# Attention in a fused two-layer kernel: V products of 512 query columns on column groups split by key tile

## The chip, the cores and the metric

The kernel runs on one core of a Trainium2 chip. The metric is the device time of one execution in microseconds. The kernel before was timed three times: 6048.47, 6043.59 and 6033.14 us, median 6043.59. One further execution was profiled.

## The reference, cut to what matters

The model has two layers over x of shape (4, 2048, 256). The change touches only the attention of the second layer. It has 4 batches of 16 heads, 64 heads in all, each with 2048 queries, 2048 keys and a head width of 16:

```python
q = (x @ Wq.T + bq).reshape(Bb, Nn, H, hd).transpose(0, 2, 1, 3)   # k, v alike
a1 = softmax(einsum('bhnd,bhmd->bhnm', q1, k1) * hd ** -0.5)       # heads 0..7
x1 = einsum('bhnm,bhmd->bhnd', a1, v1)
a2 = softmax(einsum('bhnd,bhmd->bhnm', q2, k2) * hd ** -0.5)       # heads 8..15
x2 = einsum('bhnm,bhmd->bhnd', a2, v2)
out = concatenate([x1 - lv * x2, x2], axis=-1) @ Wp.T + bp
```

What must come out of the changed part, for each head, is a sum over 2048 keys of exp(score) times v for 16 columns, and the sum of exp(score) itself, by which it is divided.

## The kernel before, in words

The program first runs the first layer and the projections, then the expert network, then `attend` (the attention of all heads), then a short output stage. In the profiled execution `attend` takes the stretch from about 2,905 us to 5,892 us.

`attend` writes out one block for each engine by hand. The order of the work on each engine is the order of its program, and semaphores tie the engines together. A **step** is one half (1,024 queries, `QB`) of one head, so there are 128 steps. The loops of PE, ACT and SP hold 8 steps (4 heads), that of DVE 2. A step has eight **slots** (`SLOTS_A`); one slot covers two key tiles of 128 keys. In each slot PE's program (`step`, L1382) does, in this order:

- three of the slot's four score products (`score`, L1341 to L1347): keys of one tile against 512 queries, in bf16, 98 rows deep, into one of three PSUM banks;
- in slot 1 a small transposition (`turn`, L1335) and in slot 3 the `normalise` of the step before (L1357);
- two `peak` pairs (L1327 to L1333) for the next step: two bf16 products of 64 rows each, side by side, into a ring of two double banks. DVE takes their maximum over 1,024 values (`peak`, L1455), which becomes the softmax offset;
- the fourth score product;
- `values` (L1349) of the slot before: the V products.

ACT evaluates the exponential of each score bank (L1438) into the tile `E`, which holds four slots of two key tiles of 1,024 queries in f32. Once a step, in slot 1, it copies the finished V sums from PSUM to the tile `osb` (`copy_out`, L1426 to L1429).

`values` multiplies the 128 x 32 block of `vst` for one key tile (16 columns of V, a column of ones, 15 columns of zeros) by `E`. The output has 32 rows, so the array is used as four column groups of 32 columns; group q writes rows 32q to 32q+31 of one PSUM bank, `O`, and takes the q-th range of `QG` = 256 queries. For each of the two key tiles there are four products, one for each group:

```python
for kk in range(2):
    for q in range(4):
        mm = pe.matmul(O[32 * q:32 * q + 32, :], m.vst[:, par, 2 * sl + kk, :], m.E[:, sl % 4, kk, bass.ts(q, QG)],
                       start=(sl == 0 and kk == 0), stop=(sl == SLOTS_A - 1 and kk == 1), skip_group_check=True)
```

All operands are f32. The profile shows two passes, each with its weight load (LDWEIGHTS) and MATMUL, for every f32 product here, so a call of `values` is 8 products and 16 MATMULs. An f32 transposition is one pass.

`normalise` on PE turns `osb` (128 x 256) with two transpositions of 128 x 128 into a ring buffer, so that queries stand on partitions. DVE's `normalise` (L1472) then takes the reciprocal of the sums (L1478) and multiplies (L1480) into the result tile `A`; that multiplication frees the ring buffer, for which PE's second `peak` pair of slot 3 waits.

SP issues the loads of q, k and v two heads ahead and writes the softmax offsets into the q tile. POOL combines the experts' output during the first part of `attend` (`combine_experts`).

Of the kernel before, what the change touches and what calls it, by code (L numbers as in the profile page):

```python
# [6 lines left out]
F32 = mybir.dt.float32  # L7
# [3 lines left out]
ALU = mybir.AluOpType  # L11
# [3 lines left out]
P = 128  # L15
# [17 lines left out]
H1, HD = 16, 16  # L33
# [1157 lines left out]
LAMBDA_INIT = 0.8  # L1191
HEADS = B * H1
STACK = 6 * HD
QB, QG = 1024, 256
KT = L // P
FT = 4

# [34 lines left out]
def attend(nc, io, m):  # L1232

    with ExitStack() as ctx:
        s = stage_sems(nc, ctx, "att", "init loaded v_loaded v_free score ex av o_copy o2 ring ring_free mpart mfin mneg mhi mlo mrow rec")
        ring, S, O = [m.pair[0], m.pair[1]], [m.bank[4], m.bank[5], m.bank[6]], m.bank[7][:, 0:QG]
        SLOTS_A, CHUNKS = KT // 2, 2 * KT
        NRING = 2 * SLOTS_A + 2
# [15 lines left out]
        with nc.Block() as block:  # L1254
# [70 lines left out]
            @block.tensor  # L1325
            def _(pe):
                def peak(i, kh, buf, n, wait):  # L1327

                    pe.wait_ge(s.ring_free, wait)
                    pe.matmul(ring[n % 2][:, 0, :], m.qs[0:64, buf, bass.ts(i, P)], m.ks[0:64, buf, bass.ts(2 * kh, BANK)],  # L1330
                              start=True, stop=True)
                    pe.matmul(ring[n % 2][:, 1, :], m.qb[64:P, buf, bass.ts(i, P)], m.kb[64:P, buf, bass.ts(kh, BANK)],  # L1332
                              start=True, stop=True).then_inc(s.ring, 1)  # L1333

                def turn(n, wait, mf):  # L1335

                    pe.wait_ge(s.mfin, mf)
                    pe.wait_ge(s.ring_free, wait)
                    pe.transpose(ring[n % 2][0:8, 0, 0:P], m.mx[:], m.ident[:]).then_inc(s.ring, 1)

                def score(l, u, t, j, half):  # L1341

                    kt, hf = l // 2, l % 2
                    pe.wait_ge(s.ex, CHUNKS * t + l + 1 - chunks_back(u, l) + EX0)
                    pe.matmul(S[chunk_bank(u, l)], m.ks[0:STACK + 2, j, bass.ts(kt, P)],  # L1345
                              m.qs[0:STACK + 2, j, half * QB + hf * BANK:half * QB + (hf + 1) * BANK],
                              start=True, stop=True).then_inc(s.score, 1)  # L1347

                def values(sl, par):  # L1349

                    for kk in range(2):
                        for q in range(4):
                            mm = pe.matmul(O[32 * q:32 * q + 32, :], m.vst[:, par, 2 * sl + kk, :], m.E[:, sl % 4, kk, bass.ts(q, QG)],  # L1353
                                           start=(sl == 0 and kk == 0), stop=(sl == SLOTS_A - 1 and kk == 1), skip_group_check=True)
                    mm.then_inc(s.av, 1)

                def normalise(n, wait, t1):  # L1357

                    pe.wait_ge(s.o_copy, t1)
                    pe.wait_ge(s.ring_free, wait)  # L1360
                    for i in range(2):
                        mm = pe.transpose(ring[n % 2][:, 0, bass.ts(i, P)], m.osb[:, bass.ts(i, P)], m.ident[:])
                    mm.then_inc(s.ring, 1)

                pe.wait_ge(s.init, 4)
                pe.wait_ge(s.loaded, LOAD)
                n = 0
                for half in range(2):
                    for i in range(8):
                        for kh in range(2):  # L1370
                            peak(8 * half + i, kh, 0, n, n + 1)
                            n += 1
                    if half == 0:
                        turn(n, n + 1, 1)
                        n += 1
                assert n == PRO

                for q in range(4):
                    pe.matmul(O[32 * q:32 * q + 32, :], m.vst[:, 1, q, :], m.E[:, 3, 0, bass.ts(q, QG)],
                              start=True, stop=True, skip_group_check=True)  # L1380

                def step(h, t, j, half):  # L1382

                    u, local = 2 * j + half, 0
                    nxt = (j + 1) % 4

                    def w():
                        return PRO + NRING * t + local + 1
                    pe.wait_ge(s.mrow, 32 * (t + 1))
                    if half == 0:  # L1390
                        pe.wait_ge(s.loaded, LOAD * (h + 2))
                        pe.wait_ge(s.v_loaded, 16 * (h + 1))
                    for sl in range(SLOTS_A):
                        for c in range(3):
                            score(4 * sl + c, u, t, j, half)
                        if sl == TURN_AT:
                            turn(PRO + local, w(), t + 2)
                            local += 1
                        if sl == NORM_AT:
                            normalise(PRO + local, w(), t + 1)  # L1400
                            local += 1
                        for kh in range(2):
                            peak(8 * half + sl, kh, nxt, PRO + local, w())
                            local += 1
                        score(4 * sl + 3, u, t, j, half)

                        pe.wait_ge(s.ex, CHUNKS * t + 4 * sl + EX0)
                        if sl == 1:
                            pe.wait_ge(s.o_copy, t + 1)
                        values((sl - 1) % SLOTS_A, (j if half or sl else j + 1) % 2)  # L1410
                    assert local == NRING

                with pe.Fori(0, HEADS // 4) as g:
                    for j in range(4):
                        for half in range(2):
                            step(4 * g + j, 8 * g + 2 * j + half, j, half)
                t = 2 * HEADS
                pe.wait_ge(s.ex, CHUNKS * t + EX0)
                values(SLOTS_A - 1, (HEADS - 1) % 2)
                normalise(PRO, PRO + NRING * t + 1, t + 1)  # L1420

# [24 lines left out]

            @block.vector
            def _(dve):
                dve.sem_inc(s.ring_free, RF0)
                dve.sem_inc(s.av, AV0)  # L1450
                dve.sem_inc(s.o2, 1)
# [20 lines left out]
                def normalise(slot, half, t, n, ready):  # L1472
                    dve.wait_ge(s.ring, ready)
                    dve.sem_inc(s.o2, 1)
                    o = ring[n % 2][:, 0, 0:2 * P]

                    dve.wait_ge(s.ring_free, ready - 1 + RF0)
                    dve.reciprocal(m.rec, o.rearrange("p (i c) -> p i c", c=32)[:, :, HD:HD + 1]).then_inc(s.rec, 1)  # L1478
                    dve.wait_ge(s.rec, t + 1)
                    dve.tensor_tensor(m.A[:, bass.ds(slot, 1), 8 * half:8 * half + 8, :].rearrange("p o (g b) d -> p (o b) g d", b=2),  # L1480
                                      o.rearrange("p (b g c) -> p b g c", b=2, c=32)[:, :, :, 0:HD],
                                      m.rec.rearrange("p (b g) o -> p b g o", b=2).to_broadcast([P, 2, 4, HD]), ALU.mult).then_inc(s.ring_free, 1)

                n = 0
                for half in range(2):
# [117 lines left out]
def build_attention(nc, io):  # L1603
    with ExitStack() as ctx:
        t = {}

        def sb(name, shape, dt=F32, c=ctx):
            t[name] = c.enter_context(nc.sbuf_tensor("at_" + name, shape, dt))[:]
# [6 lines left out]
        m = named(**t)  # L1615
        with ExitStack() as c2:
            sb("lam", [P, 4, P], F32, c2); sb("lsum", [P, 6, 8], F32, c2); sb("lm", [P, 2], F32, c2)
            m = named(**t)
            s = stage_sems(nc, c2, "at_load", "w_in prod sum low ex diff mean")
# [37 lines left out]
        m = named(**t)  # L1657
        with ExitStack() as c2:
            sb("E", [P, 4, 2, QB], F32, c2)
            sb("qs", [P, 4, L], BF16, c2); sb("qb", [P, 4, L], BF16, c2)  # L1660
            sb("ks", [P, 4, L], BF16, c2); sb("kb", [P, 4, L // 2], BF16, c2)
            sb("vst", [P, 2, KT, 32], F32, c2)
            sb("osb", [P, QG], F32, c2)
            sb("mpart", [P, 16], F32, c2); sb("mx", [P, 8], F32, c2); sb("mneg", [8, P], F32, c2)
            sb("mrow", [8, 2, P], BF16, c2); sb("rec", [P, 8, 1], F32, c2)
            sb("y", [P, 2, FT, D], F32, c2); sb("fsum", [P, FT, D], F32, c2); sb("gidx", [P, 2, TILES], U32, c2); sb("gate", [P, 2, TILES], F32, c2)
            sb("gate_in", [P, 2, TILES], F32, c2); sb("units", [P, 2, TILES], F32, c2)
            for n in ("looked_up", "gate_ready", "moved", "gated", "summed"):
                t[n] = c2.enter_context(nc.semaphore(n))
            m = named(**t)  # L1670
            attend(nc, io, m)
# [70 lines left out]
```

## Time and profile before

| what | value |
|---|---|
| median of three runs | 6043.59 us (6033.14 to 6048.47) |
| profiled execution, its own time | 6045.45 us |
| its span | 6044.0 us |
| what lies around the span | 1.45 us |
| PE busy | 5114.4 us, 85% of the span |
| DVE busy | 4314.5 us, 71% |
| ACT busy | 3431.0 us, 57% |
| POOL busy | 1430.3 us, 24% |
| mean granted TensorE clock | 0.940 |

A busy share is an average over stages with different limits, and MATMULs overlap on PE, so that a busy PE need not be a PE at its limit. What bounds a stage is read from its own stretch of the timeline: which engine's work follows without a gap, and what the others wait for there.

### The profile page before, as it was taken

To read this page: it belongs to the slowest core of one execution; us is meant where nothing else is said; L and a number is where in the kernel's file an instruction comes from. 1 tells how busy PE (TensorE), PEld (TensorE's weight loads), DVE (VectorE), ACT (ScalarE), POOL (GpSimd) and SP (SyncE) were. 2 spreads that over 40 slices of the span, in tenths; PEclk is the share of its full clock that TensorE was granted. 3 is DMA by queue.
4 is the path that set the end of the run, shared out by engine and by line. 5 is a ranking of instruction groups with operands and counts; after the bars stand their busy time and mean duration, and the time that the engine had idled before them with its cause. 6 is when DMAs were issued, how large, how long until landed. Compare 5 with 4: busy or idle time off the path is not lost. (4 is left out here: it accounts for less than half of the span.)

```text
span 6044.0 us, 100922 instructions
## 1 busy us (share of the span) xinstructions
PE 5114.4 (85%) x32123; PEld 2161.5 (36%) x32123; DVE 4314.5 (71%) x5419; ACT 3431.0 (57%) x5923; POOL 1430.3 (24%) x885
## 2 busy tenths in 40 slices
PE   5775775766664999997899999999999999999995
PEld 3232233223222666664233333333333333333334
DVE  5984994995893111112888888888888888888884
ACT  5763663764661111111577777777777777777772
POOL 2843852872772000001760000000000000000004
PEclk8996997997896999998899999999999999999998
DMA  3203002002003112112331111111111111111114
GB/s 112 86 28 98 0 15 84 28 7 82 23 1 126 53 60 70 60 60 71 104 101 41 33 31 28 28 31 34 28 28 28 36 29 28 28 35 29 28 28 167
DMA packets 351511, 300.27 MB, mean 50 GB/s; under 512 B 169184, under 2 KB 320992, under 8 KB 350432
## 3 DMA queue, kind: packets, MB, share of 16 engines
q1 hardware_dynamic: 336192, 251.90, 14.6%
q0 software_dynamic: 14848, 42.09, 2.2%
q8 instruction: 295, 4.83, 0.3%
q14 instruction: 176, 1.44, 0.1%
HBM read 175.78 MB, written 117.57 MB: 49 GB/s over the span
## 5 line engine op out<-in xcount | busy, mean ns | idle before, releaser
L1455 DVE TENSOR_REDUCE at_mpart<-at_ps 128x1 f32<-128x1024 f32 x2080 | 2445.0, 1217 | 302.7 <-PE at_ps L1332 285.3
L1438 ACT ACTIVATE at_E<-at_ps 128x512 f32<-128x512 f32 x4096 | 2149.6, 603 | 883.4 <-PE at_ps L1345 883.3
L1345 PE MATMUL at_ps<-at_qs,at_ks 98*128 98x512 bf16 x4096 | 1256.3, 389 | 47.9 <-issue 46.6
L1353 PE MATMUL at_ps<-at_E,at_vst 128*32 128x256 f32 x16400 | 1109.9, 389 | 0.0
L1330 PE MATMUL at_ps<-at_ks,at_qs 64*128 64x512 bf16 x2080 | 701.3, 391 | 170.7 <-DVE at_A L1480 79.7
L1332 PE MATMUL at_ps<-at_kb,at_qb 64*128 64x512 bf16 x2080 | 701.3, 391 | 0.0
L1555 POOL TENSOR_TENSOR at_f<-at_f,at_sig 128x1024 f32<-128x1024 f32 x16 | 37.1, 2346 | 2751.2 <-ACT at_sig L1585 2751.2
L1345 PEld LDWEIGHTS at_ps<-at_qs,at_ks 98*128 98x128 bf16 x4096 | 317.4, 97 | 869.6 <-ACT at_E L1438 603.9
L843 POOL TENSOR_TENSOR l_work<-l_work 128x1024 f32<-128x1024 f32 x256 | 604.4, 2361 | 79.0 <-DVE l_work L852 70.4
L739 PE MATMUL l_ps<-l_bc,l_sel 96*128 96x512 bf16 x1024 | 313.3, 395 | 328.4 <-DVE l_work L852 126.7
L1353 PEld LDWEIGHTS at_ps<-at_E,at_vst 128*32 128x32 f32 x16400 | 430.7, 110 | 416.2 <-ACT at_E L1438 186.0
L1087 PE MATMUL ff_ps<-ff_xt,ff_w 128*128 128x512 f32 x1280 | 557.8, 594 | 0.8 <-ACT ff_xt L1133 0.8
L777 PE MATMUL l_ps<-l_work,l_ident 128*128 128x512 f32 x1024 | 490.3, 601 | 5.1 <-DVE l_work L873 5.1
L1140 ACT ACTIVATE ff_g<-ff_ps 128x512 f32<-128x512 f32 x160 | 95.6, 598 | 682.4 <-PE ff_ps L1087 682.4
L1155 DVE TENSOR_TENSOR ff_ht<-ff_g,ff_ps 128x512 f32<-128x512 f32 x160 | 110.1, 688 | 486.6 <-ACT ff_g L1140 486.6
L1330 PEld LDWEIGHTS at_ps<-at_ks,at_qs 64*128 64x128 bf16 x2080 | 181.9, 93 | 752.7 <-issue 333.8
L801 ACT ACTIVATE l_ps<-l_lnd,l_adec 128x1024 f32<-128x1024 f32 x256 | 286.1, 1117 | 240.9 <-DVE l_work L865 240.4
L837 POOL TENSOR_TENSOR l_work<-l_u,l_work 128x512 f32<-128x512 f32 x256 | 324.6, 1268 | 395.8 <-ACT l_work L788 395.6
L1087 PEld LDWEIGHTS ff_ps<-ff_xt,ff_w 128*128 128x128 f32 x1280 | 243.8, 191 | 291.3 <-issue 288.3
L873 DVE TENSOR_TENSOR l_work<-l_work,l_ps 128x1024 f32<-128x1024 f32 x256 | 312.7, 1221 | 0.3
L865 DVE TENSOR_TENSOR_SCAN l_work<-l_ps,l_carry,l_work 128x1024 f32<-128x1024 f32 x128 | 301.2, 2353 | 7.3 <-issue 7.3
L865 DVE TENSOR_TENSOR_SCAN l_work<-l_ps,l_work 128x1024 f32<-128x1024 f32 x128 | 293.0, 2289 | 16.3 <-ACT l_ps L801 10.3
(199 smaller groups left out, 4651.2 us busy)
## 6 DMA issues: line engine op xcount, KB each, us to landing
at_ks<-kp SPq DMA_DIRECT2D x396, 64.0 KB
ff_xin<-xd SPq DMA_DIRECT2D x41, 512.0 KB, 4.4
xd<-l_zero SPq DMA_DIRECT2D x4, 5120.0 KB, 33.6
yd<-ff_yout SPq DMA_DIRECT2D x40, 512.0 KB, 3.2
at_qs<-qp SPq DMA_DIRECT2D x132, 128.0 KB
at_qb<-qp SPq DMA_DIRECT2D x132, 128.0 KB
qp<-l_work SPq DMA_DIRECT2D x96, 128.0 KB
kp<-l_work SPq DMA_DIRECT2D x96, 128.0 KB
```

The costliest lines, as they stand in the source:

```text
L739: mm = pe.matmul(dst[:, q, :], m.sel[:, bass.ts(row, P)], m.bc3[:, t0 + BANK * q:t0 + BANK * (q + 1)], start=True, stop=True)
L777: mm = pe.matmul(y[:, q, :], m.ident[:], hc[i % 2][:, bass.ts(q, BANK)], start=False, stop=True, skip_group_check=True)
L837: pool.tensor_tensor(w[i % 2][:, HI], m.u[:, k, t0 + BANK:t0 + HALF], Bs[i % 2], ALU.mult).then_inc(s.wb, 1)
L843: pool.tensor_tensor(bx[i % 2], w[i % 2], inv[i % 2], ALU.mult).then_inc(s.bx, 1)
L865: dve.tensor_tensor_scan(h[i % 2], flat(pdec), bx[i % 2], m.carry[:, k, n:n + 1] if t0 else 0.0, ALU.mult, ALU.add).then_inc(s.h, 1)
L1087: mm = pe.matmul(HID[mt % 2][:, half, :], m.w1[:, e, k, col:col + P], m.xt[:, c % 2, k, :], start=(k == 0), stop=(k == KD - 1))
L1330: pe.matmul(ring[n % 2][:, 0, :], m.qs[0:64, buf, bass.ts(i, P)], m.ks[0:64, buf, bass.ts(2 * kh, BANK)], start=True, stop=True)
L1332: pe.matmul(ring[n % 2][:, 1, :], m.qb[64:P, buf, bass.ts(i, P)], m.kb[64:P, buf, bass.ts(kh, BANK)], start=True, stop=True).then_inc(s.ri ...
L1345: pe.matmul(S[chunk_bank(u, l)], m.ks[0:STACK + 2, j, bass.ts(kt, P)], m.qs[0:STACK + 2, j, half * QB + hf * BANK:half * QB + (hf + 1) * B ...
L1353: mm = pe.matmul(O[32 * q:32 * q + 32, :], m.vst[:, par, 2 * sl + kk, :], m.E[:, sl % 4, kk, bass.ts(q, QG)], start=(sl == 0 and kk == 0), ...
L1438: act.activation(m.E[:, sl % 4, c // 2, bass.ts(c % 2, BANK)], S[chunk_bank(u, l)], ACT.Exp, scale=SCALE).then_inc(s.ex, 1)
L1455: dve.tensor_reduce(m.mpart[:, job:job + 1], ring[n % 2].rearrange("p a b -> p (a b)"), AX_X, ALU.max).then_inc(s.ring_free, 1)
```

## The change

A product of `values` now takes 512 queries (`QG` = 512). The four column groups hold two ranges of 512 queries for each of the two key tiles of a slot: group 2*kk + r takes key tile kk and query range r. A call of `values` is 4 products, 8 MATMULs in two passes each. Groups q and q + 2 hold partial sums for the same queries, over different key tiles. They are added when `osb` is turned: in place of two transpositions there are four f32 products of a 128 x 128 block of `osb` with `selsum`, a 128 x 64 matrix that has a one in rows p and p + 64 of column p. `O` fills its PSUM bank and `osb` is 512 wide, so that the copy on ACT is of 128 x 512. DVE makes `selsum` once, and its last multiplication walks the output in another order over the same number of elements.

```diff
-QB, QG = 1024, 256
+QB, QG = 1024, 512
...
                     for kk in range(2):
-                        for q in range(4):
-                            mm = pe.matmul(O[32 * q:32 * q + 32, :], m.vst[:, par, 2 * sl + kk, :], m.E[:, sl % 4, kk, bass.ts(q, QG)],
-                                           start=(sl == 0 and kk == 0), stop=(sl == SLOTS_A - 1 and kk == 1), skip_group_check=True)
+                        for r in range(2):
+                            q = 2 * kk + r
+                            mm = pe.matmul(O[32 * q:32 * q + 32, :], m.vst[:, par, 2 * sl + kk, :], m.E[:, sl % 4, kk, bass.ts(r, QG)],
+                                           start=(sl == 0), stop=(sl == SLOTS_A - 1), skip_group_check=True)
                     mm.then_inc(s.av, 1)
...
                     pe.wait_ge(s.ring_free, wait)
-                    for i in range(2):
-                        mm = pe.transpose(ring[n % 2][:, 0, bass.ts(i, P)], m.osb[:, bass.ts(i, P)], m.ident[:])
+                    for i in range(4):
+                        mm = pe.matmul(ring[n % 2][:, 0, bass.ts(i, 64)], m.osb[:, bass.ts(i, P)], m.selsum[:], start=True, stop=True)
                     mm.then_inc(s.ring, 1)
 
                 pe.wait_ge(s.init, 4)
+                pe.wait_ge(s.sel, 1)
...
                 for q in range(4):
-                    pe.matmul(O[32 * q:32 * q + 32, :], m.vst[:, 1, q, :], m.E[:, 3, 0, bass.ts(q, QG)],
+                    pe.matmul(O[32 * q:32 * q + 32, :], m.vst[:, 1, q, :], m.E[:, 3, 0, bass.ts(q % 2, QG)],
...
             def _(dve):
+                dve.tensor_tensor(m.selsum[:], m.ident[:, 0:64], m.ident[:, 64:P], ALU.add).then_inc(s.sel, 1)
...
-                    dve.tensor_tensor(m.A[:, bass.ds(slot, 1), 8 * half:8 * half + 8, :].rearrange("p o (g b) d -> p (o b) g d", b=2),
-                                      o.rearrange("p (b g c) -> p b g c", b=2, c=32)[:, :, :, 0:HD],
-                                      m.rec.rearrange("p (b g) o -> p b g o", b=2).to_broadcast([P, 2, 4, HD]), ALU.mult).then_inc(s.ring_free, 1)
+                    dve.tensor_tensor(m.A[:, bass.ds(slot, 1), 8 * half:8 * half + 8, :].rearrange("p o (r i) d -> p (o i) r d", r=2),
+                                      o.rearrange("p (i r c) -> p i r c", r=2, c=32)[:, :, :, 0:HD],
+                                      m.rec.rearrange("p (i r) o -> p i r o", r=2).to_broadcast([P, 4, 2, HD]), ALU.mult).then_inc(s.ring_free, 1)
...
-            sb("osb", [P, QG], F32, c2)
+            sb("osb", [P, QG], F32, c2); sb("selsum", [P, 64], F32, c2)
```

## Rows read from the trace of the kernel before

**Rows 1.** The page: the profiled span.

```profile
span 6044.0 us, 100922 instructions
```

**Rows 2.** The 128 steps: length, busy us of PE, PEld, DVE, ACT, POOL, granted clock, DMA.

```profile
2910.00:5892.00 2982.00, 2816.40 (x24902) 978.06 (x24900) 2568.02 (x2808) 2162.47 (x4212) 200.67 (x155) 0.99 0.15 37
```

**Rows 3.** The same stretch by line: busy us, mean ns | idle before, releasers.

```profile
L1455 DVE TENSOR_REDUCE at_mpart<-at_ps 128x1 f32<-128x1024 f32 x2046 | 2406.3, 1217 | 278.7 <-PE at_ps L1332 261.2
...
L1353 PE MATMUL at_ps<-at_E,at_vst 128*32 128x256 f32 x16384 | 1108.3, 388 | 0.0
```

**Rows 4.** The timeline of one ordinary slot: start us, us, engine, line, what.

```profile
4513.02 0.82 PE L1345 MATMUL at_ps<-at_qs,at_ks 98*128 98x512 bf16 x3
...
4513.78 0.39 PE L1330 MATMUL at_ps<-at_ks,at_qs 64*128 64x512 bf16 x1
...
4514.21 2.36 DVE L1455 TENSOR_REDUCE at_mpart<-at_ps 128x1 f32<-128x1024 f32 x2 [0.27 <-PE at_ps L1332]
...
4514.32 0.39 PE L1345 MATMUL at_ps<-at_qs,at_ks 98*128 98x512 bf16 x1
...
4514.64 1.07 PE L1353 MATMUL at_ps<-at_E,at_vst 128*32 128x256 f32 x16
...
4515.64 0.82 PE L1345 MATMUL at_ps<-at_qs,at_ks 98*128 98x512 bf16 x3
```

**Rows 5.** V products (L1353) in flight at the start and end of a call.

```profile
4512.00:4512.20 0.20, 0.18 (x4) 1.00 0.00 0
...
4512.88:4512.90 0.02, 0.02 (x4) 1.00 0.00 0
```

**Rows 6.** f32 products of 256 and 512 columns in the expert stage: runs, then means.

```profile
1977.46 7.07 PE L1098 MATMUL ff_ps<-ff_w,ff_ht 128*128 128x256 f32 x32
1984.37 6.17 PE L1087 MATMUL ff_ps<-ff_xt,ff_w 128*128 128x512 f32 x14
...
L1087 PE MATMUL ff_ps<-ff_xt,ff_w 128*128 128x512 f32 x1248 | 543.9, 594 | 0.8 <-ACT ff_xt L1133 0.8
L1098 PE MATMUL ff_ps<-ff_w,ff_ht 128*128 128x256 f32 x1239 | 273.9, 379 | 0.0
```

**Rows 7.** The timeline of a slot 3, around the normalise of the step before.

```profile
4504.81 0.39 PE L1362 MATMUL at_ps<-at_ident,at_osb 128*128 128x128 f32 x2
...
4505.12 0.39 PE L1330 MATMUL at_ps<-at_ks,at_qs 64*128 64x512 bf16 x1
...
4505.42 0.21 DVE L1478 RECIPROCAL at_rec<-at_ps 128x8 f32<-128x8 f32 x1 [0.52 <-PE at_ps L1362]
...
4505.79 0.29 DVE L1480 TENSOR_TENSOR at_A<-at_ps,at_rec 128x128 f32 x1 [0.16 <-DVE at_rec L1478]
4505.99 2.35 DVE L1455 TENSOR_REDUCE at_mpart<-at_ps 128x1 f32<-128x1024 f32 x2
...
4506.14 0.39 PE L1330 MATMUL at_ps<-at_ks,at_qs 64*128 64x512 bf16 x1 [0.62 <-DVE at_A L1480]
```

**Rows 8.** f32 weight loads of 128 columns behind short products (L213): a run, its durations.

```profile
69.26 0.97 PEld L213 LDWEIGHTS l_ps<-l_wr,l_x0T 128*128 128x128 f32 x8 [1.46 <-ACT l_x0T L571]
...
L213 PEld LDWEIGHTS l_ps<-l_wr,l_x0T x256: 186/333/338, 69.3 to 1407.3; 128*128 128x128 f32 x128
```

**Rows 9.** ACT copies out of PSUM, 512 and 256 columns, by line.

```profile
L788 ACT COPY l_work<-l_ps 128x512 f32<-128x512 f32 x256 | 150.0, 586 | 123.0 <-PE l_ps L739 108.9
...
L1429 ACT COPY at_osb<-at_ps 128x256 f32<-128x256 f32 x129 | 47.2, 366 | 1.2 <-PE at_ps L1353 1.2
```

**Rows 10.** The timeline of a slot 1: the copy, the V products, the exponentials after.

```profile
4521.89 0.37 ACT L1429 COPY at_osb<-at_ps 128x256 f32<-128x256 f32 x1
...
4522.93 1.07 PE L1353 MATMUL at_ps<-at_E,at_vst 128*32 128x256 f32 x16
...
4524.44 2.06 ACT L1438 ACTIVATE at_E<-at_ps 128x512 f32<-128x512 f32 x4 [0.70 <-PE at_ps L1345]
```

**Rows 11.** The timeline where PE's loop of eight steps starts over.

```profile
4589.55 1.46 PE L1345 MATMUL at_ps<-at_qs,at_ks 98*128 98x512 bf16 x3 [3.27 <-issue]
```

More of the change, by code:

```diff
@@ L1234, in attend @@
     with ExitStack() as ctx:
-        s = stage_sems(nc, ctx, "att", "init loaded v_loaded v_free score ex av o_copy o2 ring ring_free mpart mfin mneg mhi mlo mrow rec")
+        s = stage_sems(nc, ctx, "att", "init sel loaded v_loaded v_free score ex av o_copy o2 ring ring_free mpart mfin mneg mhi mlo mrow rec")
         ring, S, O = [m.pair[0], m.pair[1]], [m.bank[4], m.bank[5], m.bank[6]], m.bank[7][:, 0:QG]
```

## The prediction, written before the changed kernel ran

> **What bounds the kernel now.** I read the span first, then the busy table of the 128 steps, the groups by line there, and at last the timeline of single slots. The profiled span is 6044.0 us [rows 1]; the execution took 6045.45 us, 1.86 us over the median of 6043.59, so a sum made against it is lowered by 2 us at the end.
>
> The steps fill 2982 us, in which PE is busy for 2816, DVE for 2568 and ACT for 2162, at a mean granted clock of 0.99 [rows 2]. The busy shares alone don't say which of PE and DVE sets the pace. DVE's maxima take 2406 us of it, and DVE stands idle before them for 261 us waiting for PE's peak products [rows 3]. The ordinary slot shows how: from the first score at 4513.02 to the first score of the next slot at 4515.64 is 2.62 us, and PE's work follows without a gap (a second peak pair stands between the rows shown), while DVE's two maxima take 2.36 us and wait 0.27 us for PE [rows 4]. So **PE bounds the ordinary slot**, with DVE some 10% behind it. Within the slot, the V products hold PE from 4514.64 to 4515.64, 1.00 us.
>
> In slot 3 the order is a chain through both engines: two transpositions, DVE's reciprocal (it waited 0.52 us for them), DVE's multiplication, and then PE's second peak pair, before which PE was idle for 0.62 us [rows 7]. No slot behind it has time to give back, since PE runs there without a gap. **What lengthens normalise on PE lengthens the step.**
>
> **The V products.** What bounds their 1.00 us? At the start of a call four are in flight, and four are at its end [rows 5]; sixteen passes in rounds of four fill the call. In the expert stage, f32 passes of 256 columns follow each other at (7.07 - 0.379) / 31 = 0.216 us, those of 512 columns at (6.17 - 0.594) / 13 = 0.429 us [rows 6]. Four rounds of 0.216 make 0.863 us of the 1.00; the other 0.14 us is the staggered start of the groups, the first weights, and emptying before the next kind of product. So the call is bound by streaming, on four groups side by side, not by its number of instructions. Afterwards there are two rounds of 512 columns, 0.858 us. The columns for each group are the same: before 4 passes x 256, after 2 x 512. The gain is 0.005 us a call, over 128 x 8 = 1,024 calls **5 us**. The bounds: at the least nothing; at the most half of the 0.14 us, if all of that were a price of each round, 0.07 x 1,024 = 72 us. I take 5, as the two paces of rows 6 measure just this exchange.
>
> A rule speaks for more. The Trainium skill, "TensorEngine Tiling (Array Packing)", section "Instruction Overhead", gives each matmul an overhead of about 60 cycles; by it eight instructions fewer would save, as an estimate at 2.4 GHz, 0.2 us a call. The two paces of rows 6 disagree, as a pass of 512 columns takes 1.99 times one of 256.
>
> **Normalise.** Two transpositions, one pass each, become four f32 products of two passes each: eight passes, each with a weight load of 128 columns, each streaming 64 columns. Now the two take 0.39 us from the first start to the last end [rows 7], at a mean length of 0.274 (0.39 less 0.274 is a spacing of 0.114). The nearest row for the new passes is a run of f32 loads of 128 columns behind products of 8 columns: eight loads in 0.97 us, one of them 0.186 us at that clock, so they follow each other at (0.97 - 0.186) / 7 = 0.112 us [rows 8]. Streaming 64 columns at the pace of rows 6 takes 0.054 us and fits beneath a load. Six more passes x 0.112, less 0.054 because the last one streams 64 columns and not 128, is **+0.62 us** for each of 129 normalises (the count of the copies [rows 9]): **+80 us**. It lies on the chain of slot 3: DVE's wait of 0.52 us grows to about 1.14, and PE's second peak pair comes as much later. Bounds: if loads cost nothing, 8 x 0.054 - 2 x 0.107 = +0.22 us, 28 us; if a load and its product went in series, 8 x 0.166 - 2 x 0.107 = +1.11 us, 143 us. I take 0.62, because rows 8 show the same load behind an even shorter product.
>
> **The copy on ACT.** 512 columns take 0.586 us where 256 take 0.366 [rows 9], +0.22 us each. It covers nothing but ACT's own work: the V products that wait for it start at 4522.93, 0.67 us after its end at 4522.26, and ACT is idle for 0.70 us before the next slot's exponentials [rows 10]. I cost it at nothing; without that cover it is 0.22 x 129 = 28 us, and the next to be late would be PE's scores, which wait for a free bank.
>
> **DVE and the rest.** The reciprocal has the same 8 elements and the multiplication the same 128, in runs of 16. Reciprocal and multiplication take 0.21 and 0.29 us [rows 7], so the 120 further elements cost 0.08 us; an order that halved or doubled their pace is worth -0.04 to +0.08 us, -5 to +10 us in all; I take zero. `selsum` is one small operation at the start, under 0.3 us, while PE still waits for the first loads; the four products that open the bank stream 512 columns, +0.4 us once. No DMA and no queue of SP or POOL is moved. PE's new wait for `selsum` stands ahead of the first peak only.
>
> Where PE's loop starts over, PE waits 3.27 us for nothing that the trace shows [rows 11], once in eight steps, 16 times. PE's program loses 128 instructions a step in the V products and gains 12 in normalise. If that wait went with the program's length altogether, it would give back 16 x 3.27 = 52 us, and at the least nothing. I take nothing, as running slots show no such wait [rows 4].
>
> **The sum.** 6045.45 + 80 - 5 + 0 + 0.4 = 6121; less 2 for the median: **6120 us**, 1.3% slower.
>
> **Rivals.**
> 1. *DVE becomes the bound* (faster). If a pass of a V call cost issue time and not columns, eight passes would make the call some 0.4 us shorter (half of the 0.86); PE would fall behind DVE's pace, and DVE's 0.27 us of waiting would go in the six slots without turn and normalise: 0.27 x 6 x 128 = 207 us, 6120 - 207 = 5913. It decides from 0.10 us a slot on, where 0.10 x 768 cancels normalise. By the rule quoted above, 0.2 x 768 = 154 us would go, which gives 5966. Rows 5 and 6 speak against it; for it speaks only that 16 passes in 1.00 us is an even 0.06 us each. Chance 0.05.
> 2. *Loads hidden*: normalise costs 0.22 us, or part of the wait at the loop's start goes: 6121 - 52 - 2 = 6067. For it: weight loads overlap products elsewhere. Against: rows 8. Chance 0.08.
> 3. *The copy is exposed*: 6120 + 28 = 6148. Against: 0.67 us of cover. Chance 0.06.
> 4. *Only two groups run together*, because the two pairs now hold different key tiles: four rounds of 0.429 and not two, +0.86 us a call, 6120 + 880 = 7000. Nothing in rows 5 shows that groups need the same weights. Chance 0.03.
>
> The forecast itself has 0.78.
>
> **Range.** A measurement of this kernel tells about 0.3%, 18 us, from no change. The forecast's own spread is 6100 to 6140, from DVE's order and from small errors of the pace; rivals 2 and 3 stretch it to 6065 and 6150. Left out are rivals 1 and 4, the serial normalise at 6183 and a little of each edge. Faster by over 0.3%: rival 1, 0.05. Within 0.3%: half of rival 2, whose 6067 lies 23 us above, 0.04. Slower: the rest, 0.91.
>
> **What would show it.** In the changed profile: 8,200 passes of L1353, with calls still near 1.00 us and four in flight; 1,032 passes of the turning products, spaced by 0.11 us; DVE's wait before the reciprocal near 1.14 us; the copy near 0.59 us with the V products not waiting for it; an ordinary slot still 2.62 us with DVE waiting 0.27. A call of 0.8 us or less makes the term for the V products wrong, a spacing under 0.08 or over 0.14 us that for normalise; an ordinary slot in which DVE no longer waits would mean rival 1.

## The result and the profile after

| | median, us | runs |
|---|---|---|
| kernel before | 6043.91 | 8 (6026.78 to 6051.76) |
| changed kernel | 6105.86 | 7 (6095.29 to 6117.44) |
| ratio | 1.0105 | 95% interval 1.0089 to 1.012 |

The changed kernel is 62 us slower; 1.05% of 6043.91 is 63 us, with an interval of 54 to 73. Forecast were 6120 us and a range from 6065 to 6150.

The page of the changed kernel, with its span and the groups that answer to [rows 1, 3]:

```profile
span 6103.9 us, 86076 instructions
...
L1458 DVE TENSOR_REDUCE at_mpart<-at_ps 128x1 f32<-128x1024 f32 x2080 | 2444.8, 1217 | 287.6 <-PE at_ps L1332 271.0
L1345 PE MATMUL at_ps<-at_qs,at_ks 98*128 98x512 bf16 x4096 | 1251.9, 388 | 42.0 <-issue 40.8
L1354 PE MATMUL at_ps<-at_E,at_vst 128*32 128x512 f32 x8200 | 1104.2, 611 | 0.0
```

The profiled execution holds 15,000 instructions fewer and half as many passes of the V products (8,200), and yet these keep PE busy for as long as before: 1104.2 us, against 1108.3 in [rows 3]. The timeline of an ordinary slot, to be held beside [rows 4]:

```profile
4351.79 0.82 PE L1345 MATMUL at_ps<-at_qs,at_ks 98*128 98x512 bf16 x3
...
4352.98 2.36 DVE L1458 TENSOR_REDUCE at_mpart<-at_ps 128x1 f32<-128x1024 f32 x2 [0.25 <-PE at_ps L1332]
...
4353.42 1.06 PE L1354 MATMUL at_ps<-at_E,at_vst 128*32 128x512 f32 x8
4354.42 0.82 PE L1345 MATMUL at_ps<-at_qs,at_ks 98*128 98x512 bf16 x3
```

The slot takes 4354.42 - 4351.79 = 2.63 us, the V products 1.00 us from their start to the next score, and DVE still waits 0.25 us for PE's peaks. Nothing moved here. The timeline of a slot 3, to be held beside [rows 7]:

```profile
4344.93 0.82 PE L1345 MATMUL at_ps<-at_qs,at_ks 98*128 98x512 bf16 x3
...
4345.59 1.00 PE L1363 MATMUL at_ps<-at_selsum,at_osb 128*128 128x64 f32 x8
...
4346.53 0.39 PE L1330 MATMUL at_ps<-at_ks,at_qs 64*128 64x512 bf16 x1
...
4346.82 0.21 DVE L1481 RECIPROCAL at_rec<-at_ps 128x8 f32<-128x8 f32 x1 [1.14 <-PE at_ps L1363]
4347.19 0.29 DVE L1483 TENSOR_TENSOR at_A<-at_ps,at_rec 128x128 f32 x1 [0.16 <-DVE at_rec L1481]
...
4347.54 0.39 PE L1330 MATMUL at_ps<-at_ks,at_qs 64*128 64x512 bf16 x1 [0.62 <-DVE at_A L1483]
...
4349.18 0.82 PE L1345 MATMUL at_ps<-at_qs,at_ks 98*128 98x512 bf16 x3
```

Here is the loss. Two passes in 0.39 us have become eight in 1.00, DVE's wait before the reciprocal has gone from 0.52 to 1.14 us, and everything behind it, the multiplication, PE's idle 0.62 us, the second peak pair, comes 0.62 us later and in the same order.

### The profile page after: what moved, and what is told of

It is laid out like the page before. It is cut to its first block and busy times, and to the rows that moved or that the text cites. A ratio compares the mean times of both kernels' runs of the same rounds, so it can differ in the third digit from the quotient of the medians.

```text
span 6103.9 us, 86076 instructions
## 1 busy us (share of the span) xinstructions
PE 5171.2 (85%) x24697; PEld 1987.5 (33%) x24697; DVE 4316.5 (71%) x5420; ACT 3455.4 (57%) x5923; POOL 1429.9 (23%) x885
## 5 line engine op out<-in xcount | busy, mean ns | idle before, releaser
L1345 PE MATMUL at_ps<-at_qs,at_ks 98*128 98x512 bf16 x4096 | 1251.9, 388 | 42.0 <-issue 40.8
L1354 PE MATMUL at_ps<-at_E,at_vst 128*32 128x512 f32 x8200 | 1104.2, 611 | 0.0
L794 ACT ACTIVATE l_work<-l_lnd,l_ainv 128x1024 f32<-128x1024 f32 x256 | 294.9, 1152 | 0.0
```

## The experiments

Nine kernels were run. Ratios are against the kernel before, timed on the same chip beside them.

**The V products alone.** Old turning, new V products.

```diff
-                    for i in range(4):
-                        mm = pe.matmul(ring[n % 2][:, 0, bass.ts(i, 64)], m.osb[:, bass.ts(i, P)], m.selsum[:], start=True, stop=True)
+                    for i in range(2):
+                        mm = pe.transpose(ring[n % 2][:, 0, bass.ts(i, P)], m.osb[:, bass.ts(i, P)], m.ident[:])
```

> The new V products alone: eight passes of 512 columns a call, but the old turning of two transpositions, so that the second half of the queries and the sum over the groups are left out. Theory (a V call is bound by the columns that each group streams): a call stays at 1.00 us, at most 0.01 us shorter, the ordinary slot stays at 2.62 us, and the kernel takes 5 us less than the kernel before, which the times can't tell from none. Rival (passes have a price of their own): a call of 0.8 us or less and 75 us or more off the kernel before.

Measured: 6036.03 us against 6049.19, ratio 0.998 (0.9971 to 0.999), that is 6 to 18 us less. Two lines of its timeline show the call:

```profile
4513.16 1.06 PE L1354 MATMUL at_ps<-at_E,at_vst 128*32 128x512 f32 x8
4514.16 0.82 PE L1345 MATMUL at_ps<-at_qs,at_ks 98*128 98x512 bf16 x3
```

A call stays at 1.00 us, so the rival with a price for each pass falls. The small gain is somewhat over the 5 us of the forecast; where the rest lies is taken up below.

**The longer turning alone.** The kernel before, with eight passes for the same result.

```diff
-                    for i in range(2):
-                        mm = pe.transpose(ring[n % 2][:, 0, bass.ts(i, P)], m.osb[:, bass.ts(i, P)], m.ident[:])
+                    for i in range(4):
+                        mm = pe.matmul(ring[n % 2][:, 0, bass.ts(i, 64)], m.osb[:, bass.ts(i // 2, P)], m.ident[:, bass.ts(i % 2, 64)], start=True, stop=True)
```

> The kernel before with its V products, and only the turning made longer: four f32 products of 64 columns of the identity (eight passes with a load of 128 columns each) in place of two transpositions, the same result. Theory (loads of 0.112 us, on the chain of slot 3): the last pass starts 0.67 us later than that of two transpositions, DVE's wait before the reciprocal grows from 0.52 to about 1.14 us, a step takes 0.6 us more, the kernel 70 to 85 us more than before. Rival (loads hide): +28 us. If the V products cost the changed kernel something, this one is clearly faster than it.

Measured: 6120.84 us against 6049.19, ratio 1.0127 (1.011 to 1.0144), which is 1.27% of 6049 or 77 us (67 to 87); the medians lie 72 us apart. The timeline of its slot 3:

```profile
4301.99 1.00 PE L1362 MATMUL at_ps<-at_ident,at_osb 128*128 128x64 f32 x8
...
4303.93 0.39 PE L1330 MATMUL at_ps<-at_ks,at_qs 64*128 64x512 bf16 x1 [0.62 <-DVE at_A L1480]
```

The same 1.00 us and the same 0.62 us behind it as in the changed kernel. The turning alone costs what was forecast for it, and a little more than the whole change; the V products give the little back.

**Two groups in place of four.**

```diff
-                    for kk in range(2):
+                    for kk in range(1):
                         for r in range(2):
```

> The changed kernel with the V products of the first key tile of each slot only: two groups work and two are idle; the other half of the keys is left out of the sums. Theory (groups run side by side, each bound by its own columns): half the passes, but a call stays within 0.03 us of 1.00 us, and the kernel within 15 us of the changed one. Rival (the passes queue behind one another, or pairs of groups take turns): a call falls to about 0.57 us, the ordinary slot to DVE's 2.4 us, and the kernel by 150 us or more.

Measured: 6115.17 us, ratio 1.0122 (1.0105 to 1.0139), beside the changed kernel's 1.0105. A call and what follows it:

```profile
4016.86 1.05 PE L1354 MATMUL at_ps<-at_E,at_vst 128*32 128x512 f32 x4
4017.85 0.82 PE L1345 MATMUL at_ps<-at_qs,at_ks 98*128 98x512 bf16 x3
```

Half of the work is gone and the call is still 0.99 us long. So the four groups run side by side, also where two of them hold another key tile; each needs the time of its own columns. The rival of two groups in turn falls, and so does any price for each pass within a call.

**Half the columns in as many passes.**

```diff
-                            mm = pe.matmul(O[32 * q:32 * q + 32, :], m.vst[:, par, 2 * sl + kk, :], m.E[:, sl % 4, kk, bass.ts(r, QG)],
+                            mm = pe.matmul(O[32 * q:32 * q + 32, 0:256], m.vst[:, par, 2 * sl + kk, :], m.E[:, sl % 4, kk, bass.ds(r * QG, 256)],
```

> The changed kernel with 256 of the 512 columns in each V product: as many passes on as many groups, half the queries left out. Theory (columns bound the call): a call falls from 1.00 to about 0.57 us; PE then needs 2.19 us for an ordinary slot, DVE becomes the bound at about 2.40 us, and the kernel takes 130 to 200 us less than the changed one. Rival (a price for each pass): a call of 0.9 us or more and no gain beyond 30 us.

Measured: 5896.3 us, ratio 0.9754 (0.9738 to 0.9771). Against the changed kernel that is 1.0105 - 0.9754 = 3.5%, some 210 us; a little more than the upper end of what was expected. The timeline of four ordinary slots:

```profile
4536.34 4.62 DVE L1458 TENSOR_REDUCE at_mpart<-at_ps 128x1 f32<-128x1024 f32 x4 [0.19 <-PE at_ps L1332]
...
4536.84 0.64 PE L1354 MATMUL at_ps<-at_E,at_vst 128*32 128x256 f32 x8
4537.41 0.82 PE L1345 MATMUL at_ps<-at_qs,at_ks 98*128 98x512 bf16 x3
...
4541.15 4.62 DVE L1458 TENSOR_REDUCE at_mpart<-at_ps 128x1 f32<-128x1024 f32 x4 [0.19 <-PE at_ps L1332]
```

The call falls to 4537.41 - 4536.84 = 0.57 us, and DVE becomes the bound: four maxima take 4.62 us and wait 0.19 us, 2.40 us a slot, and PE's peaks wait 195.2 us in all for DVE's maxima, where they waited 43.3 us in the changed kernel. This is what rival 1 would have looked like, and what it would have been worth. A call gets shorter with its columns, not with its instructions.

**Normalise in another place.** In the changed kernel, PE's part moves behind the V products of slot 3, DVE's behind the two maxima.

```diff
-                        if sl == NORM_AT:
-                            normalise(PRO + local, w(), t + 1)
-                            local += 1
                         for kh in range(2):
                             peak(8 * half + sl, kh, nxt, PRO + local, w())
                             local += 1
...
                         values((sl - 1) % SLOTS_A, (j if half or sl else j + 1) % 2)
+                        if sl == NORM_AT:
+                            normalise(PRO + local, w(), t + 1)
+                            local += 1
...
-                        if sl == NORM_AT:
-                            normalise(h + half, 1 - half, t, PRO + local, PRO + NRING * t + local + 1)
-                            local += 1
                         for kh in range(2):
                             peak(2 * sl + kh, PRO + local, PRO + NRING * t + local + 1)
                             local += 1
+                        if sl == NORM_AT:
+                            normalise(h + half, 1 - half, t, PRO + local, PRO + NRING * t + local + 1)
+                            local += 1
```

> The changed kernel with normalise moved within slot 3, on PE from ahead of the peaks to behind the V products, on DVE behind the slot's two maxima; nothing left out. Theory (normalise costs what it does because DVE and then PE's second peak pair wait for it in turn): the eight passes still take about 0.9 us of PE, but DVE no longer waits 1.14 us before the reciprocal and PE no longer 0.62 us before the peak; slots 3 and 4 together fall from 6.86 to about 6.24 us, the kernel by 60 to 85 us, to about 6030. Rival (the cost is PE's time for the passes alone and doesn't hang on the place): within 15 us of the changed kernel.

Measured: 6034.95 us against 6049.18, ratio 0.998 (0.997 to 0.999): 71 us below the changed kernel. Slots 3 and 4 on its timeline:

```profile
4297.53 0.82 PE L1345 MATMUL at_ps<-at_qs,at_ks 98*128 98x512 bf16 x3
...
4300.14 1.10 PE L1363 MATMUL at_ps<-at_selsum,at_osb 128*128 128x64 f32 x8
4301.08 0.81 PE L1345 MATMUL at_ps<-at_qs,at_ks 98*128 98x512 bf16 x3
4301.47 0.21 DVE L1481 RECIPROCAL at_rec<-at_ps 128x8 f32<-128x8 f32 x1 [0.40 <-PE at_ps L1363]
...
4302.19 0.39 PE L1330 MATMUL at_ps<-at_ks,at_qs 64*128 64x512 bf16 x1
...
4303.82 0.82 PE L1345 MATMUL at_ps<-at_qs,at_ks 98*128 98x512 bf16 x3
```

They take 4303.82 - 4297.53 = 6.29 us where the changed kernel takes 4351.79 - 4344.93 = 6.86 (the first scores of its two fences above). The passes are as long as before, 0.94 us up to the next score, but PE's wait of 0.62 us is gone: three scores and a peak pair now stand between the turning and the pair that needs the buffer, and DVE has two maxima to take while PE turns. So the cost of normalise came from its place as well as from its passes.

**The same move in the kernel before.** The edit is the same.

> The kernel before with the same move of normalise; nothing left out. Theory: PE's 0.62 us before the second peak pair of slot 3 and DVE's 0.52 us go, a wait of about 0.4 us stands before the second peak pair of slot 4, slots 3 and 4 together fall from 6.25 to about 5.93 us, the kernel by 30 to 50 us, to about 6003: faster than both kernels. Against the moved changed kernel it is 25 to 40 us ahead, less than the 62 us between the two in the old place, as DVE's wait takes back part. Rival (PE has no idle time that the move could use): within 15 us of the kernel before.

Measured: 6002.13 us against 6049.18, ratio 0.9925 (0.9912 to 0.9938). Its timeline over slots 3 and 4:

```profile
4287.51 0.82 PE L1345 MATMUL at_ps<-at_qs,at_ks 98*128 98x512 bf16 x3
...
4290.12 0.44 PE L1362 MATMUL at_ps<-at_ident,at_osb 128*128 128x128 f32 x2
...
4291.09 0.21 DVE L1478 RECIPROCAL at_rec<-at_ps 128x8 f32<-128x8 f32 x1
...
4291.80 0.39 PE L1330 MATMUL at_ps<-at_ks,at_qs 64*128 64x512 bf16 x1 [0.27 <-DVE at_A L1480]
...
4293.45 0.82 PE L1345 MATMUL at_ps<-at_qs,at_ks 98*128 98x512 bf16 x3
```

5.94 us for the two slots, a reciprocal that waits for nothing, and 0.27 us left of PE's wait. It is 47 us ahead of the kernel before. Between the two moved kernels lie 33 us, where 62 lay in the old place. There PE's wait of 0.62 us stood behind the turning in both kernels, and the longer passes came on top of it; here the kernel before has 0.27 us of PE's wait left, and the longer passes fill it.

**Half the copy.**

```diff
-                    act.copy(m.osb, O).then_inc(s.o_copy, 1)
+                    act.copy(m.osb[:, 0:256], O[:, 0:256]).then_inc(s.o_copy, 1)
```

(`osb` is set to one at the start, which is not shown.)

> The changed kernel with ACT's copy cut back to 256 of 512 columns; the sums of the other half of the queries are left out. Theory (the longer copy hides behind ACT's idle time and is done before the V products want the bank): within 10 us of the changed kernel, and the same step of 23.2 us. Rival (the copy is exposed): 28 us less than the changed kernel.

Measured: 6111.69 us, ratio 1.01 (1.0084 to 1.0115), beside 1.0105 with the whole copy. By line, the copies of the changed kernel and of this one:

```profile
L1431 ACT COPY at_osb<-at_ps 128x512 f32<-128x512 f32 x129 | 75.0, 581 | 1.2 <-PE at_ps L1354 1.2
```
```profile
L1431 ACT COPY at_osb<-at_ps 128x256 f32<-128x256 f32 x129 | 47.4, 367 | 1.2 <-PE at_ps L1354 1.2
```

A difference of 0.214 us for each copy, and none in the time: the copy is hidden.

**Longer loops in the kernel before.** The forecast took the wait at the restart of PE's loop as untouched by the program's length. Here PE's and ACT's loops hold 16 steps; the scores then take their tiles by `j % 4`, which is not shown.

```diff
-                with pe.Fori(0, HEADS // 4) as g:
-                    for j in range(4):
+                with pe.Fori(0, HEADS // 8) as g:
+                    for j in range(8):
                         for half in range(2):
-                            step(4 * g + j, 8 * g + 2 * j + half, j, half)
+                            step(8 * g + j, 16 * g + 2 * j + half, j, half)
...
-                with act.Fori(0, HEADS // 4) as g:
-                    for u in range(8):
-                        step(8 * g + u, u)
+                with act.Fori(0, HEADS // 8) as g:
+                    for u in range(16):
+                        step(16 * g + u, u)
```

> The kernel before with the loops of PE and ACT holding 16 steps and not 8, nothing left out: half as many restarts, a program of twice the length. Theory (PE's wait at the loop's start is a price of each restart): 7 waits of about 3.1 us in place of 15, with the slow steps around them gone as well (a restart step takes 27.5 us and an ordinary one 22.6): 30 to 45 us less than the kernel before. Rival (the wait goes with the program's length): 7 waits of about 6 us, and within 15 us of the kernel before.

Measured: 6002.28 us against 6045.52, ratio 0.9925 (0.9911 to 0.9938), 43 us less. The scores' group of its page, whose idle time is what answers to [rows 11]:

```profile
L1345 PE MATMUL at_ps<-at_qs,at_ks 98*128 98x512 bf16 x4096 | 1251.8, 388 | 24.0 <-issue 22.3
```

22.3 us are 7 waits of 3.2 us, where the kernel before has 15 of 3.1 us: half as many waits, each as long. The wait belongs to the restart, not to the length of what is restarted.

**Both.** The kernel before with normalise moved and loops of 16 steps.

> The kernel before with normalise moved behind the V products of slot 3, and with loops of 16 steps; nothing left out. Theory: the two gains lie in different steps and add up, 47 us and 30 to 45 us, to about 5965 us. Rival (the moved normalise had already used what a restart leaves): within 10 us of the moved kernel with loops of 8 steps, about 6000.

Measured: 5962.4 us against 6045.52, ratio 0.9863 (0.9848 to 0.9878): 1.4% faster than the kernel before and 143 us ahead of the changed one. The gains nearly add up (83 us, of 47 + 43 = 90); this is the fastest version that computes the reference, and it keeps the old V products and the old turning.

## Why the prediction was right, and what in it was off

**The bound.** Right: PE bounds the ordinary slot before and after, at 2.62 and 2.63 us. With the V products cut to 0.57 us DVE took over at 2.40 us, close behind PE as the forecast had it.

**The V products.** Mechanism right. By the starts in the trace the most frequent length of a call, up to the next score, went from 1.003 to 0.998 us, the 5 ns that the two paces of [rows 6] gave. The rule of the Trainium skill ("TensorEngine Tiling (Array Packing)", section "Instruction Overhead"), taken as a price on top of the columns, would have made calls of 0.8 us, as an estimate; the trace does not agree with that price for passes that run side by side. The runs with two groups and with half the columns show that a call here goes with the columns of one group.

**Normalise.** Right in size and place: 0.62 us forecast; DVE's wait before the reciprocal grew by 0.62 us, and the turning alone cost 77 us against 80. That the figure fits so closely is in part luck. In the changed kernel the starts of the eight passes lie 0.11 us apart, as forecast, but the first two only 0.06 us; and the record of the last pass, 0.275 us, is no shorter than that of a transposition (0.270), where 0.054 us had been taken off for its 64 columns. The two errors cancel.

**The copy.** Right: 0.58 us each, hidden, as the run with half the copy shows. In the changed kernel a copy ends at 4339.94 + 0.58 = 4340.52 us, and the V products of that slot begin at 4341.14.

**DVE.** Right to cost at nothing: the multiplication took 0.29 us in both orders.

**The sum** was 14 us too high: a loss of 76 us was forecast, 62 were measured, and the interval allows 54 to 73. The trace shows where most of it lies. From one copy to the next, a step without a restart of PE's loop went from 22.72 to 23.32 us in the median, 0.60 us more, where the forecast has 0.62 - 8 x 0.005 = 0.58. The 15 steps with a restart did not grow; they went from 27.5 to 27.2 us in the mean. The step that was mis-sized is "I take nothing" for the wait at the loop's start. Its bounds were 0 and 52 us. The scores' group of the page of the kernel before, whose line in the changed kernel stands above:

```profile
L1345 PE MATMUL at_ps<-at_qs,at_ks 98*128 98x512 bf16 x4096 | 1256.3, 389 | 47.9 <-issue 46.6
```

In the changed kernel it is 40.8 us in place of 46.6, 15 waits in each (the prediction counts 16), so about 6 us came back. The run with the V products alone shows 40.2 us, the one with the turning alone 47.9 us. So this goes with the V products, and with the 5 us of the calls it makes 11 us, about the 12 us that the V products alone gained. With 77 - 12 = 65 us the two parts account for the 62 us that were measured for both. What else made the restart steps shorter is not shown to come from the change: they spent 49 us at a granted clock of 0.50 in the changed kernel and 68 us in the kernel before, but 66 us in the run with the V products alone.

**Rivals.** Rival 1 had a condition that was not met. Its price of 207 us lies near the 210 us seen when the columns were halved, in part by chance: there an ordinary slot lost 2.63 - 2.40 = 0.23 us, 177 us over 768 slots, and the rest came from the other two slots of a step. Rival 2 fell in its first half, the hidden loads, with the run on the turning; its second half, that part of the wait at the loop's start goes, came true with 6 of its 52 us. Rival 3 fell with the run on the copy, rival 4 with that of two groups.

## What to carry to other kernels

Before merging small products into fewer wide ones, ask whether the passes are bound by columns or by their number: two rows of the same element type, at two widths, answer it. Here, where four groups already streamed side by side, the exchange gave 5 ns a call. Price the work that the new layout moves elsewhere by its weight loads, and look where it stands: a short operation between two engines that wait for each other in turn costs its full length, and placing it where the other engine has work in hand gave more here (47 us in the kernel before) than the wide products could (12 us). Count the restarts of an engine's loop: half as many gave 43 us here.

## What the runs showed of the hardware that was not expected

A call of V products is as long with two working column groups as with four (0.99 and 1.00 us). Each restart of PE's loop held it for 3.1 us with a body of 8 steps and for 3.2 us with one of 16; in the kernel before, from one copy to the next, a step with a restart in it took 27.5 us in the mean, where the median step took 22.7. Part of that is the clock: behind the wait of [rows 11] the granted clock was 0.50 (1.2 GHz) until 4596.3 us. Halving the number of restarts was worth 43 us.

The prediction called this a wait for nothing that the trace shows. The trace's DMA packets do show something there: in all eleven kernels, at every restart, a packet of 16 KB starts on the queue that the page calls "q8 instruction", and PE's first score follows 3.0 to 3.2 us after that start in the mean. The pages count fewer of these packets with a shorter program for PE and with fewer restarts; in order, the kernel before, the changed kernel, and the kernel before with loops of 16 steps:

```profile
q8 instruction: 295, 4.83, 0.3%
```
```profile
q8 instruction: 231, 3.78, 0.3%
```
```profile
q8 instruction: 279, 4.57, 0.3%
```

In the five kernels with 16 passes a call, this packet starts 1.1 to 1.3 us after the start of the last V call, and the first score follows 4.2 to 4.3 us after that call's start. In the six with 8 or 4 passes it is 0.6 to 0.8 and 3.6 to 3.8 us, also where the 8 passes have 256 columns (0.6 and 3.6). So what the changed kernel gained at a restart goes with the number of passes, not with their columns. That PE waits for this packet is argued from the order in time; no run changed it alone.
